# The last layer's threshold search: one expert per partition, and counting by an accumulating comparison

### Which function is being tuned?

```python
logits = xt @ Wg
probs = jax.nn.softmax(logits, axis=-1)
pT = probs.T
_, top_idx = jax.lax.top_k(pT, cap)
sel = jnp.zeros((E, T), dtype=bool).at[jnp.arange(E)[:, None], top_idx].set(True)
masked = jnp.where(sel, pT, -jnp.inf)
assigned = sel.any(axis=0)
tok2exp = jnp.where(assigned, jnp.argmax(masked, axis=0), jnp.argmax(pT, axis=0))
...
for e in range(E):
    gate = jnp.where(tok2exp == e, weights, 0.0)
    h = jax.nn.gelu(xt @ W1[e], approximate=False) @ W2[e]
    out = out + gate[:, None] * h
```

### Which lines change?

The keys are turned by two TensorE transposes, so that a partition holds 256 keys of one expert only (16 partitions for each expert), and copied from PSUM to SBUF. The candidates of a partition are then three scalars. Each candidate is one instruction that compares 256 keys with its scalar and accumulates the hits into one count; the reduction over 768 hits is no longer there. A matrix that has a one where two partitions hold the same expert, made from an iota on GpSimd and two VectorE instructions, takes the place of the matrix of ones. At the end the threshold of each partition is turned back to a row of 8 on every partition and copied from PSUM. The weights' staging keeps its place in the step.

```diff
+        self.keys_turned = sem("keys_turned")
...
-    def search(self, nc, weights):
+    def search(self, nc, weights, rows, ident):
...
+                @block.gpsimd
+                def _(pool):
+                    pool.iota(apart[:, :], pattern=[[1, P]], base=P, channel_multiplier=-1).then_inc(apart_made, 1)
+                    pool.wait_ge(apart_made, 1)
...
+                    step.done(dve.tensor_tensor(above[:, 2, :], pairs[:, 0, :], pairs[:, 1, :], ALU.bitwise_or))
+                    dve.wait_ge(apart_made, 1)
+                    step.then(dve.tensor_scalar(apart[:, :], apart[:, :], E - 1, None, ALU.bitwise_and))
+                    step.done(dve.tensor_scalar(same[:, :], apart[:, :], 0.0, None, ALU.is_equal))
+                    dve.wait_ge(self.keys_turned, 1)
+                    step.then(dve.tensor_copy(turned[:, :], kt[:, 0:W]))
                     for i in range(15):
-                        step.then(dve.tensor_tensor(cand[:, :, :], self.thr[:, :].rearrange("p (c e) -> p c e", c=1).broadcast_to([P, 3, E]),
-                                                    above[:, :, i:i + 1].broadcast_to([P, 3, E]), ALU.bitwise_xor))
+                        step.then(dve.tensor_tensor(cand[:, :], own[:, :].broadcast_to([P, 3]), above[:, :, i], ALU.bitwise_xor))
                         for c in range(3):
-                            ins = dve.tensor_tensor(hit[:, c], self.key[:, :, :], self.spread(cand[:, c, :].bitcast(F32)), ALU.is_ge)
-                            step.done(ins)
-                        step.wait()
-                        step.done(dve.tensor_reduce(part[:, :, :], hit[:, :, :, :], AX.X, ALU.add))
+                            step.done(dve.tensor_scalar(passed[:, c, :], turned[:, :], cand[:, c:c + 1].bitcast(F32), 0.0, ALU.is_ge, ALU.add,
+                                                        accum_out=part[:, c:c + 1]))
                         if i:
                             weights.low(dve, i - 1)
                         dve.wait_ge(self.totalled, i + 1)
...
                     for n in (14, 15):
                         weights.low(dve, n)
+                    dve.wait_ge(self.keys_turned, 2)
+                    step.then(dve.tensor_copy(self.thr[:, :].bitcast(F32), kt[:, 0:E]))
 
                 @block.tensor
                 def _(pe):
+                    for j in range(W // P):
+                        ins = pe.transpose(kt[:, j * P:(j + 1) * P], rows[:, j * P // E:(j + 1) * P // E, :].rearrange("p t e -> p (t e)"), ident[:, :])
+                    ins.then_inc(self.keys_turned, 1)
                     for i in range(15):
-                        pe.wait_ge(self.step, 4 + i * 8 + 5)
-                        pe.matmul(tot[:, 0:3 * E], self.cst["ones"][:, :], part[:, :, :].rearrange("p c e -> p (c e)"), start=True, stop=True).then_inc(self.totalled, 1)
+                        pe.wait_ge(self.step, 7 + i * 7 + 4)
+                        pe.matmul(tot[:, 0:3], same[:, :], part[:, :], start=True, stop=True).then_inc(self.totalled, 1)
+                    pe.wait_ge(self.step, 7 + 15 * 7)
+                    pe.transpose(kt[:, 0:P], own[:, :].bitcast(F32).broadcast_to([P, P]), ident[:, :]).then_inc(self.keys_turned, 1)
```

More of the change, by code:

```diff
@@ L920, in __init__ @@
         self.step, self.totalled = sem("search_step"), sem("search_totalled")
+        self.keys_turned = sem("keys_turned")
     def spread(self, t):
         return t.rearrange("p (e t) -> p e t", t=1).broadcast_to([P, self.E, TT])
-    def search(self, nc, weights):
+    def search(self, nc, weights, rows, ident):
         E, tag, bits = self.E, self.tag, self.cst["bits"]
+        W = E * TT
         with ExitStack() as ctx:
             sb = lambda n, s, d=F32: ctx.enter_context(nc.sbuf_tensor(tag + n, s, d))
-            cand = sb("candidates", [P, 3, E], I32)
+            own = sb("own_threshold", [P, 1], I32)
+            cand = sb("candidates", [P, 3], I32)
             above = sb("bits_above", [P, 3, 15], I32)
[L931 to L934, removed]
+            kept = sb("kept_bits", [P, 3])
+            change = sb("change", [P, 1], I32)
+            turned = sb("keys_by_expert", [P, W])
+            passed = sb("passed", [P, 3, W])
+            part = sb("count_part_3", [P, 3])
+            apart, same = sb("apart", [P, P], I32), sb("same_expert", [P, P])
+            apart_made = ctx.enter_context(nc.semaphore(tag + "apart_made"))
             tot = ctx.enter_context(nc.psum_tensor(tag + "search_total", [P, 512], F32))
+            kt = ctx.enter_context(nc.psum_tensor(tag + "keys_T", [P, 512], F32))
             with nc.Block(no_gpsimd_drain=True) as block:
@@ L948, in _ @@
                     pairs = bits[:, 2:32].rearrange("p (s h) -> p h s", h=2)
-                    step.done(dve.memset(self.thr[:, :], 0))
+                    step.done(dve.memset(own[:, :], 0))
                     step.done(dve.tensor_copy(above[:, 0, :], pairs[:, 1, :]))
                     step.done(dve.tensor_copy(above[:, 1, :], pairs[:, 0, :]))
-                    step.then(dve.tensor_tensor(above[:, 2, :], pairs[:, 0, :], pairs[:, 1, :], ALU.bitwise_or))
+                    step.done(dve.tensor_tensor(above[:, 2, :], pairs[:, 0, :], pairs[:, 1, :], ALU.bitwise_or))
[4 more added lines that the diff above has]
+                    step.then(dve.tensor_copy(turned[:, :], kt[:, 0:W]))
                     for i in range(15):
-                        step.then(dve.tensor_tensor(cand[:, :, :], self.thr[:, :].rearrange("p (c e) -> p c e", c=1).broadcast_to([P, 3, E]),
-                                                    above[:, :, i:i + 1].broadcast_to([P, 3, E]), ALU.bitwise_xor))
+                        step.then(dve.tensor_tensor(cand[:, :], own[:, :].broadcast_to([P, 3]), above[:, :, i], ALU.bitwise_xor))
                         for c in range(3):
-                            ins = dve.tensor_tensor(hit[:, c], self.key[:, :, :], self.spread(cand[:, c, :].bitcast(F32)), ALU.is_ge)
-                            step.done(ins)
-                        step.wait()
-                        step.done(dve.tensor_reduce(part[:, :, :], hit[:, :, :, :], AX.X, ALU.add))
+                            step.done(dve.tensor_scalar(passed[:, c, :], turned[:, :], cand[:, c:c + 1].bitcast(F32), 0.0, ALU.is_ge, ALU.add,
+                                                        accum_out=part[:, c:c + 1]))
                         if i:
@@ L963, in _ @@
                         dve.wait_ge(self.totalled, i + 1)
-                        step.then(dve.scalar_tensor_tensor(out=kept[:, :, :], in0=tot[:, 0:3 * E].rearrange("p (c e) -> p c e", c=3),
-                                                           scalar=self.cap - 0.5,
-                                                           in1=above[:, 0:1, i:i + 1].broadcast_to([P, 3, E]), op0=ALU.is_ge, op1=ALU.mult))
+                        step.then(dve.scalar_tensor_tensor(out=kept[:, :], in0=tot[:, 0:3], scalar=self.cap - 0.5,
+                                                           in1=above[:, 0:1, i].broadcast_to([P, 3]), op0=ALU.is_ge, op1=ALU.mult))
@@ L967, in _ @@
                         with nc.allow_low_precision(reason="a sum of at most three equal powers of two, exact as an integer"):
-                            step.then(dve.tensor_reduce(change[:, :], kept[:, :, :].rearrange("p c e -> p e c"), AX.X, ALU.add))
-                        step.then(dve.tensor_tensor(self.thr[:, :], self.thr[:, :], change[:, :], ALU.bitwise_xor))
+                            step.then(dve.tensor_reduce(change[:, :], kept[:, :], AX.X, ALU.add))
+                        step.then(dve.tensor_tensor(own[:, :], own[:, :], change[:, :], ALU.bitwise_xor))
@@ L2399, with route1 @@
 SLOTS1 = T1 * P
-def route1(nc, io, cst, logits, r, tile_expert, ws, x_sb, sorted_ids):
+def route1(nc, io, cst, ident, logits, r, tile_expert, ws, x_sb, sorted_ids):
     with ExitStack() as c1:
@@ L2437, in route1 @@
         th = PairThreshold(nc, c1, cst, key, E1, CAP1, "r1_")
-        th.search(nc, ws)
+        th.search(nc, ws, pr, ident)
         take(nc, cst, th, key, E1, CAP1, chosen, rank, "r1_")
@@ L2813, in build @@
             sorted_ids = [c2.enter_context(nc.sbuf_tensor(f"sorted_{n}", [P, T1], d)) for n, d in (("token", I32), ("place", I32), ("weight", F32))]
-            route1(nc, io, cst, logits, r, tile_expert, ws, x_sb, sorted_ids)
+            route1(nc, io, cst, ident, logits, r, tile_expert, ws, x_sb, sorted_ids)
             sorted_experts(nc, io, ident, x_sb, both_rows, sorted_ids, tile_expert, ws, sw1, out)
```

### Where does the old version spend its time?

How to read it: one execution, slowest core, us unless ns; L and a number is a source line. 1 busy time by engine, 2 the same in 40 slices (tenths; PEclk the granted TensorE clock), 3 DMA queues, 4 the chain that set the end, 5 groups by cost and what they waited for, 6 DMA issues and landing times. The chain is left out here.

```text
span 2746.4 us, 39056 instructions
## 1 busy us (share of the span) xinstructions
PE 2279.7 (83%) x13112; PEld 1645.0 (60%) x13113; DVE 1892.5 (69%) x3482; ACT 1222.2 (45%) x2912; POOL 371.1 (14%) x390
## 2 busy tenths in 40 slices
PE   4899999999999998558889799999647878841698
PEld 3555555555555555347778699999434444431577
DVE  6788888888888788575555355554757888778333
ACT  3554444444444444221112255554546777731133
POOL 0000000000000000020007522220641011000244
PEclk8999999999999999778899899999768999975799
DMA  3666666666666667310000444442772212042132
GB/s 101 147 143 149 147 151 152 149 145 145 152 153 151 146 142 163 100 58 0 0 1 1 102 127 126 130 132 67 158 178 54 47 24 46 1 154 92 57 94 65
DMA packets 133255, 284.99 MB, mean 104 GB/s; under 512 B 28776, under 2 KB 67675, under 8 KB 133100
## 3 DMA queue, kind: packets, MB, share of 16 engines
q1 hardware_dynamic: 114903, 238.21, 36.3%
q0 software_dynamic: 16464, 44.18, 6.7%
q10 hardware_dynamic: 1733, 0.64, 0.1%
HBM read 87.90 MB, written 37.09 MB: 46 GB/s over the span
## 5 line engine op out<-in xcount | busy, mean ns | idle before, releaser
L457 ACT ACTIVATE probs<-tile,neg_max 128x1178 f32<-128x1178 f32 x256 | 318.6, 1245 | 473.5 <-DVE neg_max L546 473.5
L546 DVE TENSOR_REDUCE neg_max<-tile 128x1 f32<-128x1178 f32 x256 | 351.3, 1373 | 159.2 <-PE tile L293 159.0
L333 PE MATMUL out_acc<-probsT,v_pair 128*64 128x256 f32 (+1 forms) x2560 | 383.0, 399 | 28.9 <-DMA probsT<-probs_blocks 28.9
L555 DVE STREAM_TRANSPOSE probs_blocks<-probs 128x1152 f32<-128x1152 f32 x256 | 341.7, 1335 | 0.0
L292 PE MATMUL tile<-k_high_low,q_high_twice 128*128 128x512 f32 (+1 forms) x768 | 289.9, 378 | 7.4 <-ACT probs L457 7.4
L293 PE MATMUL tile<-k_high_low,q_low 128*128 128x512 f32 (+1 forms) x768 | 250.9, 357 | 0.0
L333 PEld LDWEIGHTS out_acc<-probsT,v_pair 128*64 128x64 f32 (+1 forms) x2560 | 141.9, 135 | 163.4 <-issue 84.9
L292 PEld LDWEIGHTS tile<-k_high_low,q_high_twice 128*128 128x128 f32 x768 | 145.1, 189 | 118.9 <-issue 89.9
L2171 ACT ACTIVATE c_exps<-c_s,c_neg_max 128x154 f32<-128x154 f32 x512 | 192.3, 403 | 30.5 <-DVE c_neg_max L2218 28.2
L1617 DVE TENSOR_TENSOR ex_gated<-ex_gated,ex_h 128x256 f32<-128x256 f32 (+1 forms) x128 | 62.3, 486 | 145.8 <-ACT ex_gated L1574 145.8
L293 PEld LDWEIGHTS tile<-k_high_low,q_low 128*128 128x128 f32 x768 | 146.6, 191 | 23.2
(11 more groups left out here) (446 smaller groups left out, 5512.1 us busy)
## 6 DMA issues: line engine op xcount, KB each, us to landing
probsT<-probs_blocks SPq DMA_DIRECT2D x768, 144.0 KB, 3.7
probsT<-probs_blocks SPq DMA_DIRECT2D x256, 160.0 KB, 3.0
ex_stage<-in_L_ffn_ew SPq DMA_DIRECT2D x48, 512.0 KB, 3.8
y_rows<-ex_y POOLq DMA_DIRECT2D x16, 640.0 KB, 3.2
q_stack<-q_hi SPq DMA_DIRECT2D x16, 512.0 KB, 8.9
w_stage<-in_L_ffn_W SPq DMA_DIRECT2D x16, 512.0 KB, 3.8
x_sb<-in_x SPq DMA_DIRECT2D x4, 1024.0 KB, 13.7
xn_rows<-ln_rows SPq DMA_DIRECT2D x8, 512.0 KB, 2.8
```

Of the source, the lines that this page charges most:

```text
L333: ins = pe.matmul(outp[h * DH:(h + 1) * DH, 0:256], v[0:rows(c), (t // 4) % 2, c, h * DH:(h + 1) * DH], pT[0:rows(c), t % 2, :, c, 2 * h:2 ...
L457: act.activation(probs[:, n % PROBS, 0:KEYS], tile[(5 * t + j) % 2][:, 0:KEYS], ACT.Exp, bias=neg_max[:, t % 2, j:j + 1], accum_out=sums[: ...
L546: dve.tensor_reduce(neg_max[:, t % 2, j:j + 1], tile[(5 * t + j) % 2][:, 0:KEYS], AX.X, ALU.max, negate=True).then_inc(maxed, 1)
L555: dve.transpose(pb[:, t % 2, :, 0:KC - 1, j, :].rearrange("p b c r -> p c b r"), probs[:, n % PROBS, 0:(KC - 1) * P].rearrange("p (c b r) ...
```

### How long did it take before?

| what | value |
|---|---|
| median of three runs | 2746.29 us |
| the profiled execution's own time | 2748.14 us |
| its span | 2746.4 us |
| search, from the threshold's first clearing to the end of the last subtraction | 2455.72 to 2521.00 us of the span |
| busy in 2475 to 2500 us: VectorE, ScalarE, TensorE | 23.83, 7.22, 3.73 us of 25.00 |
| DMA share and rate in the same stretch | 0.41, 126 GB/s |
| copy of 128x256 keys' size from PSUM on VectorE (L1015) | 0.42 us |
| starts of the small VectorE instructions ahead of the loop | 2455.73, 2455.81, 2455.89 us |

### What was expected?

VectorE was taken to bound the search: 13 steps x 0.65 = 8.5 us, plus 0.65 from the first step, less 0.7 of setup and 0.2 of copy back, net about 8.2 us. Predicted 2738 us, range 2733.5 to 2744.

### Faster or slower?

New time over old: 0.9958, so close to no change.

The kernel takes 2734.32 us (median of 6 runs, 2732.62 to 2737.55) against 2746.76 us before (6 runs); the ratio is 0.9958, 95% interval 0.9947 to 0.9969. That is 12.4 us, or 0.45%.

What follows compares the result with a forecast made beforehand.

Steps and rivals of the forecast that it cites:

- VectorE sets the pace, and what the search saves comes off the end: Search loop: VectorE has hardly a gap in the 3.98 us step; everything after waits for the threshold and last weights.
- A candidate costs 0.44 us: Counting in a search step: 0.34 us per comparison plus 0.1 us accumulator readout; three make 1.32 us against 2.00.
- The row from which the prediction argued: Nearest profile row without an accumulator: 128x256 in 10.9 us for 32, 0.34 us each, so no faster per element.
- A step falls by 0.65 us: Each search step falls by about 0.65 us to 3.3; 13 steps bring 8.5 us, the first step 0.65 more.
- The setup takes 1.2 us, of which 0.7 is lost: Ahead of the loop: expert matrix, turned keys and PSUM copy, about 1.2 us; 0.7 taken from first subtraction's slack or lost.
- The copy back: After the search: copying the threshold back adds 0.2 us.
- The weights' staging: Subtraction, load, rounding, subtraction: 6.16 us for two steps, 3.08 a step; next limit, with the loop staying above at 3.3.
- the cap: If the accumulator readout is free, staging at 3.08 us a step limits the gain to near 12 us.
- Serial readout as the way to no gain: Readouts in series at 0.25 us or more: candidate 0.66 us, no step gain, 2748 us; within 0.2% 0.25, slower 0.03.

### Why was the prediction right, and where its sum was too small?

The forecast was a gain of 8.2 us; 12.4 came. The forecast time, 2738 us, was 3.7 us too long. The mechanism was right, and most of its terms erred to the same side.

**The main cause.** On VectorE, counting the three candidates of a step takes 1.21 us in place of 2.00, and VectorE set the pace of the 15 steps. The reduction's 0.88 us are gone, and the three comparisons take 1.21 us where they took 1.12. With the turned layout kept but plain comparisons and the reduction put back, the search stretch (from the threshold's clearing to the first comparison of the selection) is 62.59 us, against 54.08 with the change and 65.68 before, and the kernel takes 2742.17 us. So of the 11.60 us that the stretch lost, the step to the accumulator brought 8.5, and the layout with plain comparisons the other 3.1. What the search loses, the end loses: the medians fall by 12.4 us.

**VectorE sets the pace, and what the search saves comes off the end.** Right. The step fell from 3.97 to 3.12 us, and stretch and total fell by nearly the same.

**A candidate costs 0.44 us: a comparison no faster per element than the old, 0.34 us, and 0.1 us to read its accumulator.** This term was mis-sized: an accumulating comparison stands 0.40 us from the next. The first half holds for the form that the change uses. It takes 0.475 us for 256 keys and 0.342 for 128, in the kernel that compares half the keys: 1.04 ns a key (minimum, median and maximum in ns; the first fence is the change, the second the kernel with half the keys).

```profile
L975 DVE TENSOR_SCALAR_CACHE_REDUCE r_passed<-r_keys_by_expert,r_candidates x45: 473/475/480, 2452.0 to 2496.3; 128x256 f32<-128x256 f32 x45
```

```profile
L975 DVE TENSOR_SCALAR_CACHE_REDUCE r_passed<-r_keys_by_expert,r_candidates x45: 341/342/347, 2454.8 to 2497.2; 128x128 f32<-128x128 f32 x45
```

Instructions of the kernel before that read two tensors have the same slope: the old comparison takes 0.420 us for 256 elements and the weights' subtraction 1.216 for 1024, again 1.04 ns an element. What was too high is the rest: the old comparisons stood 0.335 us apart (1.09 us for three, of 0.42 each), so a candidate became dearer by 0.065 us, readout included, and not by 0.1.

The row from which the prediction argued did not show this. It is a scaling instruction with two per-partition scalars, 0.407 us at 128x256. A plain comparison with one such scalar takes 0.349 us, and these stood only 0.27 us apart with the reduction put back. One with a constant takes 0.29. This suggests that each per-partition scalar adds some 0.06 us, but no run varies it alone. A form with a constant is also cheaper per element. Two comparisons with a constant in the kernel before, of 512 and of 256 elements, differ by 0.48 ns an element, less than half of the 1.04 of the two above them (busy us, then mean ns of one):

```profile
L2573 DVE TENSOR_TENSOR w_lo<-w_stage,w_hi 128x1024 fp32r<-128x1024 f32 x16 | 19.5, 1216 | 3.2 <-ACT w_hi L2567 3.2
...
L957 DVE TENSOR_TENSOR r_at_least<-r_key,r_candidates 128x256 f32<-128x256 f32 x45 | 16.4, 420 | 0.5
...
L1176 DVE TENSOR_SCALAR slot_rank<-router_key 128x512 f32<-128x512 f32 x1 | 0.4, 418 | 0.0
...
L1008 DVE TENSOR_SCALAR r_rank<-r_key 128x256 f32<-128x256 f32 x1 | 0.3, 295 | 0.0
```

After the search, in the timeline of the kernel after the change, one of two tensors and one with a constant stand side by side:

```profile
2504.78 0.43 DVE L1027 TENSOR_TENSOR r_chosen<-r_key,r_threshold 128x256 f32<-128x256 f32 x1 [0.59 <-PEq L945]
...
2506.16 0.29 DVE L1030 TENSOR_SCALAR r_rank<-r_key 128x256 f32<-128x256 f32 x1
```

The Trainium skill (VectorE: DVE Perf Modes, section on the perf-mode tier table) has fp32 `tensor_scalar` from SBUF in a double-rate mode and fp32 `tensor_tensor` and `tensor_reduce` at the single rate. The 0.29 and 0.43 us agree with that. The accumulating `tensor_scalar` of the change does not run at the double rate: its 1.04 ns a key are those of `tensor_tensor`.

**A step falls by 0.65 us.** Too little. The sum itself gave 2.00 - 1.32 = 0.68 us. The cheaper candidates add 0.11. One further term was left out: the short instructions of a step shrank with their operands, from pitches of about 0.21 us to about 0.19 (0.07 us a step). Together the step fell by 0.85 us, and 13 steps gave 11.06 us and not 8.5.

**The setup takes 1.2 us, of which 0.7 is lost.** The extra time ahead of the first candidates is 0.75 us (1.12 us after the clearing against 0.37), because GpSimd's iota and TensorE's transposes run beside VectorE. Two counts, each some 0.8 us cheaper, lie ahead of the first subtraction, where the prediction credited one step of 0.65. So they more than repay it: the first subtraction comes 5.41 us after the clearing against 6.23, 0.82 us sooner, where the prediction had it about even. The copy back cost 0.28 us in the tail; 0.2 was predicted. The sum is 0.82 + 11.06 - 0.28 = 11.60 us, where the prediction had 8.2.

**The weights' staging (load, rounding and subtraction of each piece, over two buffers) is the next limit, at 3.08 us a step.** Right, and closer than forecast. The change runs at 3.12 us: in one step ScalarE's rounding was done 0.09 us ahead of its use, and two subtractions of the loop started 0.1 us late because of it. Comparing only half of the keys should save 0.4 us a step; the step stayed at 3.09 us and VectorE waited for the rounding ahead of ten of sixteen subtractions. With a third load buffer as well the step fell to 2.71 us and the kernel to 2725.62 us. So the gain near 12 us that the prediction gave as the cap is, within the runs' spread, the one that came.

**Serial readout as the way to no gain.** It did not happen: a readout shows as 0.08 us and the next comparison starts with it.

**Open.** In each of the four changed kernels the median fell by 0.8 to 1.7 us more than the stretch of its one trace. The runs of one kernel spread over 5 to 10 us, and no run here isolates that rest.

### What carries over to other kernels?

A reduction that only counts can be absorbed by the comparison itself if the layout puts one group on a partition, so that its threshold is one scalar; here that layout cost 0.75 us ahead of the first round and 0.28 at the end, paid once for 15 rounds. Before sizing such a gain, look for the second chain that runs through the same loop: here load, rounding and subtraction over two buffers stood at 3.09 us a step, right behind the loop's new 3.12, so a further cut of the count is worth little without another buffer: comparing half the keys shortened the stretch by 1.05 us, and a third buffer by another 7.2. Take the cost of an instruction from a row of the same form with the same operands: at 128x256 an instruction with a constant took 0.29 us, with one per-partition scalar 0.35, with two 0.41, and with one and an accumulator 0.48.

### What did the runs show of the hardware that was not expected?

An accumulating comparison appears as two instructions, the comparison (0.48 us at 128x256) and a readout of 0.08 us that overlaps the next one. The Trainium skill (VectorE: DVE Perf Modes, section on two Vector instructions with no wait between them) has an operation that writes out its accumulator as two instructions, which the trace confirms.

The accumulating form takes 0.475 us for 256 keys and 0.342 for 128, and its pitch 0.40 and 0.27: about 1.04 ns a key beside some 0.13 us that do not depend on the size. The plain comparison of 256 keys takes 0.349 us, nearly what the accumulating one takes for 128. That suggests that the accumulating form runs at half the plain form's rate, and comparisons with a constant point the same way (0.295 us for 256 elements and 0.418 for 512, 0.48 ns an element). Only one size of the plain form with a per-partition scalar was run, so this is an inference. It still wins, because the reduction it replaces added 0.87 us for 768 hits (2486.32 to 2487.19 where the reduction was put back).
